# Ten dense tiles instead of fourteen among a graph kernel's destination tiles, map entries in other steps and the segment sums at the step's end

## The chip, the cores and the metric

One core of a Trainium2 chip runs the kernel. The metric is the time of one execution on the device in microseconds (us), the median of several; lower is better. The engines are TensorE (PE in the profile, PEld for its weight loads), VectorE (DVE), ScalarE (ACT), GpSimd (POOL), and SyncE (SP), which here only issues DMAs.

## The reference

Two layers of a graph network over 50000 nodes of 128 features (f32) and 12500 edges. The edges are sorted by destination, and destinations are skewed to small node numbers.

```python
h = jnp.maximum(_layernorm(x), 0.0)
neigh = segment_sum(h[src], dst, N); u = neigh + segment_sum(e_ij, dst, N)
out = relu(u @ W1 + b1) @ W2 + b2 + h                  # W1 128x512, W2 512x128
x1 = x + layernorm(out) * gamma + beta
h1 = jnp.maximum(_layernorm(x1), 0.0)
messages = silu(concat([h1[src], e], 1) @ mw1 + mb1)
aggregated = segment_sum(messages, dst, N)
y = h1 + silu(concat([h1, aggregated], 1) @ uw1 + ub1) @ uw2 + ub2
return x1 + y
```

Only nodes that are a destination get anything from an edge. For all others u and aggregated are zero, so that relu(b1) @ W2 + b2 is one constant row.

## The kernel before

**Tiles.** A tile is 896 rows (G = 7 rows for each of 128 partitions). There are 84: 14 source tiles (SRC: x gathered by the edges' source), 14 destination tiles (DST: gathered by the edges' destination) and 56 dense tiles (DENSE: consecutive nodes, which together cover all nodes as if no edge touched them). After them come 14 message groups and 14 update groups, which use stored results of the source and destination tiles and in the end scatter the destination nodes' rows over the dense output.

**Order.** `plan` (L52) writes out the order of the kinds: a first stretch of 14 source tiles with nine dense tiles between them (SRC, SRC, DENSE, SRC, SRC, DENSE, SRC, DENSE, ...), a gap of four dense tiles, then 14 pairs (DST, DENSE), then 29 dense tiles. Messages start at step MSG0 = 57 and updates at UPD0 = 73. Tiles are numbered from 0; the first destination tile is 27 and the last one 53.

**Steps.** Each engine has a function `step` that is called for s = -3 or -1 up to 93 and contains what this engine does in step s for the tiles s, s-1, s-2, ... (`is_kind(s - 5, DENSE)` asks for the kind of the tile five back). All is unrolled; within an engine the instructions run in this order and wait on semaphores. The engines' step numbers are no common clock.

- *ScalarE* (L942): waits for the chain, then h of tile s, seven activations (L952); then normalises W of tile s-2 (L983), copies h1's transposition where tile s-5 is dense (`transposed`, L972; ahead of L983 unless tile s or s+1 is a destination tile), copies e's transposition of tile s (L995) and v's of tile s-1 (L1001) for source tiles, has `hidden` (L964, relu of one of four chunks of a destination tile: chunk 2 with back -1 early, 0 with back -2, 3 with back -1 after the silu, 1 with back -2), the silu (L1020), and h1 of tile s-4 (L1037).
- *VectorE* (L1261): the chain for the three layernorms of step s-1, ten small operations (`chain`, L1224, the last at L1258 releases ScalarE's step s-1), statistics of X of tile s, then for tile s-2 the segment sum where it is a source tile (L305, out of PSUM) and the addition of the c row (L1291) or of the aggregate (L1289), then XB of tile s-1 (L1295), times gamma for s-4 (L1298), statistics of W of s-2, Z = x1 of s-4 (L1317) and its statistics, y of s-7 (L1341), the copy of h1's transposition of a destination tile s-6 (L1348), and parts of messages and updates (L476).
- *TensorE* (L1075): v's transposition of tile s-1 (L1111, behind ScalarE's copy of eT), e's of tile s (L1122), `aggregate` 2 (L1102), `hidden` 2 (L1091), y of dense tile s-6 (L1138, L1142), an update's output (L511, L515), h1's transposition of tile s-5 (L1155, L1162), `hidden` 3, `aggregate` 3, `hidden` 0, the product with UW of dense tile s-5 (L1185), an update's product (L498, L499), message products, `aggregate` 0 and 1, `hidden` 1.
- *SP* (L736) issues: x of dense tile s+3 (L743, waits for h and XB of step s-1), e (L748), masks (L757), uT (L765), stores of eT, vT and sums (L770 to L776), of h1 and x1 (L780, L783), of the output of dense tile s-8 (L793), and loads of messages and updates (L446, L454, L459).
- *GpSimd* (L857): for a source or destination tile s+3 seven indirect DMAs that gather x (L871), each about 1.3 us of its time; in a dense step of the first 27 the map from node to edge row, seven scatters (L886; the last such step does two groups); in each destination step seven reads of that map (L902), kept one step later (L929); later the messages' gathers (L922) and the scatters of the updates (L545), which wait until the dense output stores that they overwrite have landed (L540).

**Buffers** that set waits: X, W, Z and XB have four each, VT, SUM, Y and H1 two, PS[1] and PS[3] hold the hidden chunk and the aggregate in the destination stage (one each), HD keeps four hidden chunks.

Of the kernel before, what the change touches and what calls it, by code (L numbers as in the profile page):

```python
# [37 lines left out]
G = 7  # L38
# [8 lines left out]
BETWEEN = 9  # L47

# [3 lines left out]
def plan(n_edge_groups, n_dense_groups):  # L52
# [30 lines left out]
def gnn_program(nc, x, e, src_t, dst_t, prev_t, keys, after, ident, edge_no, edge_row, w1, b1, w2, b2, gamma, beta,  # L83
# [15 lines left out]
    SLOTS = {}  # L99
# [4 lines left out]
    assert max(SLOTS) < min(q for q in range(NQ) if kinds[q] == DST)  # L104
# [5 lines left out]
    def exists(q):  # L110
        return 0 <= q < NQ
# [58 lines left out]
    with ctx:  # L170
# [186 lines left out]
        zd_stored = sems("x1_dst_stored", 2)  # L357
# [75 lines left out]
        def update_sync(sp, t):  # L433
            i, n, there = update(t)
            if there:
                if n == 0:
                    for k in range(2):
                        sp.wait_ge(htd_stored[k], 16 * (NG // 2))
                        sp.wait_ge(zd_stored[k], 16 * (NG // 2))
# [286 lines left out]
        def _(sp):  # L726
# [9 lines left out]
            def step(t):  # L736
# [34 lines left out]
                if is_kind(s - 2, SRC):  # L771
# [3 lines left out]
                    sp.wait_ge(sum_done, t.at(lambda q: number(q) + 1, 2))  # L775
# [5 lines left out]
                if is_kind(s - 5, DST):  # L781
                    n = number(s - 5)
                    sp.dma_start(group_rows(zd_d, t.at(lambda q: number(q) * GR, 5)), Z[(s - 5) % 4][:]).then_inc(zd_stored[n % 2], 16)  # L783
# [58 lines left out]
            run(sp, step, -3, TICKS, loops, {0: lambda: leaders_sync(sp), MEET: meet, MEET1 + 1: meet1})  # L842

        @block.gpsimd
        def _(pool):
# [11 lines left out]
            def step(t):  # L857
                s = t.s
                if is_kind(s + 3, SRC, DST):
# [15 lines left out]
                for n in SLOTS.get(s, ()):  # L875
                    if n == 0:
                        pool.wait_ge(ready, 1)
                        pool.wait_ge(slots_cleared, 16)
                    if n >= 2:
                        pool.wait_ge(slots_set[n % 2], 16 * G * (n // 2))  # L880
                    pool.tensor_copy(MX[n % 2][:], LIX[:, n * G:(n + 1) * G]).then_inc(map_index_done, 1)
                    pool.tensor_copy(MV[n % 2][:], ROW[:, n * G:(n + 1) * G]).then_inc(map_index_done, 1)
                    pool.wait_ge(map_index_done, 2 * (n + 1))
                    take_waits(pool)
                    for u in range(G):
                        pool.indirect_dma_start(  # L886
                            out=slot_d, out_offset=bass.IndirectOffsetOnAxis(ap=MX[n % 2][:, u:u + 1], axis=0),
                            in_=MV[n % 2][:, u:u + 1], in_offset=None,
                            bounds_check=last_node, oob_is_err=False).then_inc(slots_set[n % 2], 16)
                if is_kind(s, DST):  # L890

                    n = number(s)
# [3 lines left out]
                    pool.tensor_copy(MX[n % 2][:], SRCI[:, bass.ds(t.at(lambda q: number(q) * G), G)]).then_inc(map_index_done, 1)  # L896
                    if n >= 2:
                        pool.wait_ge(slot_kept, t.at(lambda q: number(q) - 1))
                    pool.wait_ge(map_index_done, t.at(lambda q: 2 * NG + count(q, DST)))
# [26 lines left out]
                if is_kind(s - 1, DST):  # L926
                    n = number(s - 1)
                    pool.wait_ge(slots_got[n % 2], t.at(lambda q: ring(q, 16 * G), 1))
                    pool.tensor_copy(SLOT[:, bass.ds(t.at(lambda q: number(q) * G, 1), G)], MV[n % 2][:]).then_inc(slot_kept, 1)  # L929
# [469 lines left out]
```

## Time and profile before

| | us |
|---|---|
| median of 3 runs | 1213.82 |
| lowest, highest | 1211.94, 1219.68 |
| the profiled execution | 1211.17 |
| its span | 1208.6 |

The span is the time from the first to the last instruction of the profiled execution. Its rows name the engine, the kernel's line, out<-in with the program's names, and times in us. "Granted clock" (PEclk) is the mean share of TensorE's full clock. "<-issue" as a releaser means that nothing in the profile shows what was waited for.

### The profile page before, as it was taken

What the parts mean: (1) busy time and instruction counts of PE and PEld (TensorE: products, weight loads), DVE (VectorE), ACT (ScalarE), POOL (GpSimd) and SP (SyncE); (2) the same over time, 40 slices, a digit from 0 to 9 for tenths busy, and PEclk for the clock granted to TensorE, in tenths of its full rate; (3) what the DMA queues carried; (4) which work ended last, traced back from release to release, by engine and by line L of the source; (5) the groups of instructions that cost most, each with busy time, mean ns of one, the idle gap of its engine ahead of it and who ended that gap; (6) DMA issues with size and microseconds to landing.
All of it is one profiled execution on the core that took longest, in us unless ns stands there. A gap on an engine that the chain in (4) does not pass through costs nothing. (4 is left out here: it accounts for less than half of the span.)

```text
span 1208.6 us, 14254 instructions
## 1 busy us (share of the span) xinstructions
PE 792.5 (66%) x3728; PEld 510.7 (42%) x3728; DVE 937.0 (78%) x2369; ACT 896.4 (74%) x2004; POOL 748.1 (62%) x808
## 2 busy tenths in 40 slices
PE   2221444544278597878887874488888767799990
PEld 1110232322145264655565552255555334556650
DVE  3689889888997467888788879989999877677510
ACT  0376878878898487889889888699999766677540
POOL 5758586787287777677776700588886000477764
PEclk9985666666689798999999986699999989999996
DMA  5457564646332133333443334757876546676741
GB/s 151 158 165 186 143 222 153 204 162 176 130 111 58 42 112 120 126 114 116 166 141 112 103 149 144 261 172 264 293 251 234 155 181 203 224 281 234 238 168 58
DMA packets 77615, 201.84 MB, mean 167 GB/s; under 512 B 20430, under 2 KB 23367, under 8 KB 77533
## 3 DMA queue, kind: packets, MB, share of 16 engines
q1 hardware_dynamic: 57596, 174.99, 42.1%
q0 software_dynamic: 19936, 25.93, 8.2%
q8 instruction: 30, 0.49, 0.2%
q14 instruction: 53, 0.43, 0.1%
HBM read 110.54 MB, written 96.64 MB: 171 GB/s over the span
## 5 line engine op out<-in xcount | busy, mean ns | idle before, releaser
L952 ACT ACTIVATE work<-x_in,minus_mean_rstd,rstd 128x128 f32<-128x128 f32 x588 | 235.0, 482 | 121.1 <-DVE minus_mean_rstd L1258 121.0
L871 POOL DMA_INDIRECT x_in<-in_x,gather_index x196 | 218.7, 1116 | 60.0 <-issue 60.0
L1037 ACT ACTIVATE h<-x,minus_mean_rstd,rstd 128x128 f32<-128x128 f32 x588 | 234.8, 486 | 0.0
L983 ACT ACTIVATE work<-work,minus_mean_rstd,rstd 128x128 f32<-128x128 f32 x588 | 234.7, 483 | 0.0
L1185 PE MATMUL ps<-h1T,UW 128*128 128x512 f32 x224 | 122.7, 679 | 122.6 <-ACT h1T L972 122.4
L293 DVE BATCH_NORM_STATS2 stats<-x_in 128x6 f32<-128x256 f32 x336 | 141.1, 424 | 28.7 <-DMA x_in<-in_x,gather_index 28.7
L1341 DVE TENSOR_TENSOR y<-ps,x 128x896 f32<-128x896 f32 x56 | 60.6, 1082 | 114.6 <-PE ps L1142 101.0
L886 POOL DMA_INDIRECT slot_of_node_scratch<-map_value,map_index x98 | 123.1, 1256 | 27.8 <-issue 27.8
L922 POOL DMA_INDIRECT msg_h<-h_dst_scratch,gather_index x98 | 121.2, 1236 | 27.9 <-issue 27.9
L902 POOL DMA_INDIRECT map_value<-slot_of_node_scratch,map_index x98 | 111.6, 1139 | 33.1 <-issue 33.1
L293 DVE BATCH_NORM_STATS2 stats<-work 128x6 f32<-128x256 f32 x336 | 125.9, 415 | 0.0
L1091 PE MATMUL ps<-uT,W 128*128 128x512 f32 x224 | 102.1, 581 | 31.7 <-ACT hidden L964 31.7
L293 DVE BATCH_NORM_STATS2 stats<-x 128x6 f32<-128x256 f32 x336 | 119.2, 417 | 2.9
L1185 PEld LDWEIGHTS ps<-h1T,UW 128*128 128x128 f32 x224 | 45.9, 227 | 178.1 <-ACT h1T L972 142.4
L1111 PE MATMUL ps<-ident,work 128*128 128x128 f32 x98 | 24.6, 429 | 131.8 <-ACT hidden L995 131.8
L1142 PEld LDWEIGHTS ps<-UW,silu 128*128 128x128 f32 x784 | 97.7, 194 | 15.9 <-issue 1.8
L1138 PE MATMUL ps<-h,ident 128*128 128x512 f32 x224 | 103.9, 588 | 0.0
L1142 PE MATMUL ps<-UW,silu 128*128 128x128 f32 x784 | 97.4, 277 | 0.0
L1298 DVE TENSOR_TENSOR work<-work,gamma_row 128x896 f32<-128x896 f32 x84 | 91.0, 1083 | 4.8 <-ACT work L983 4.7
L1102 PE MATMUL ps<-W,hidden 128*128 128x128 f32 x784 | 93.5, 277 | 0.0
L972 ACT COPY h1T<-ps 128x896 f32<-128x896 f32 x56 | 49.8, 890 | 57.4 <-PE ps L1155 35.9
L1102 PEld LDWEIGHTS ps<-W,hidden 128*128 128x128 f32 x784 | 89.7, 192 | 5.2 <-issue 5.2
(131 smaller groups left out, 1476.5 us busy)
## 6 DMA issues: line engine op xcount, KB each, us to landing
x_in<-in_x SPq DMA_DIRECT2D x56, 448.0 KB, 4.6
out<-y SPq DMA_DIRECT2D x56, 448.0 KB
same_key_row<-same_key_scratch SPq DMA_DIRECT2D x22, 448.0 KB, 6.2
sumT_scratch<-sumT SPq DMA_DIRECT2D x22, 448.0 KB, 5.1
uT<-sumT_scratch SPq DMA_DIRECT2D x22, 448.0 KB, 5.4
e_in<-in_e SPq DMA_DIRECT2D x14, 448.0 KB, 5.3
eT_scratch<-hidden SPq DMA_DIRECT2D x14, 448.0 KB, 3.2
vT_scratch<-vT SPq DMA_DIRECT2D x14, 448.0 KB, 3.7
```

Source lines behind the costliest of these rows:

```text
L293: return dve.bn_stats(st[:, which, 2 * j:2 * j + 2, :].rearrange("p t k -> p (t k)"), paired(rows, j))
L871: pool.indirect_dma_start(out=X[(s + 3) % 4][:, u, :], out_offset=None, in_=x, in_offset=bass.IndirectOffsetOnAxis(ap=IX[n % 2][:, u:u + 1 ...
L886: pool.indirect_dma_start(out=slot_d, out_offset=bass.IndirectOffsetOnAxis(ap=MX[n % 2][:, u:u + 1], axis=0), in_=MV[n % 2][:, u:u + 1], i ...
L902: pool.indirect_dma_start(out=MV[n % 2][:, u:u + 1], out_offset=None, in_=slot_d, in_offset=bass.IndirectOffsetOnAxis(ap=MX[n % 2][:, u:u ...
L922: pool.indirect_dma_start(out=MH[n % 4][:, u, :], out_offset=None, in_=hd_d, in_offset=bass.IndirectOffsetOnAxis(ap=IX[n % 2][:, u:u + 1], ...
L952: ins = act.activation(W[s % 4][:, u, :], X[s % 4][:, u, :], ACT.Relu, bias=nb[:, 0, u:u + 1], scale=rs[:, 0, u:u + 1])
L983: ins = act.activation(W[(s - 2) % 4][:, u, :], W[(s - 2) % 4][:, u, :], ACT.Identity, bias=nb[:, 1, u:u + 1], scale=rs[:, 1, u:u + 1])
L1037: ins = act.activation(H1[q % 2][:, u, :], Z[q % 4][:, u, :], ACT.Relu, bias=nb[:, 2, u:u + 1], scale=rs[:, 2, u:u + 1])
L1102: ins = pe.matmul(PS[3][:, u * P:(u + 1) * P], HD[:, c, u * P:(u + 1) * P], W2[:, c, :], start=False, stop=(c == HC - 1), skip_group_check ...
L1138: pe.matmul(PS[2][:, lo:hi], ID[:], flat(H1[(s - 6) % 2])[:, lo:hi], start=False, stop=False, skip_group_check=True)
L1142: ins = pe.matmul(PS[2][:, u * P:(u + 1) * P], S1[n % 2][:, u, :], U2[:], start=False, stop=True, skip_group_check=True)
L1185: ins = pe.matmul(PS[0][:, lo:hi], UW[:, 0, :], flat(HT[number(s - 5) % 2])[:, lo:hi], start=True, stop=True)
```

## The change

It changes the order of the tiles: the gap has five dense tiles (GAP) and ten dense tiles (BEYOND) are spread among the 14 destination tiles, so four times two destination tiles follow each other; 32 dense tiles follow. The order from tile 28 is D D d D d D D d D d D d D D d D d D D d D d D d (D destination, d dense). MSG0 becomes 54 and UPD0 70; the last destination tile is 50. GpSimd's map entries (SLOTS) and map reads (GETS) move into steps without a gather, and the entries stand ahead of the gather in the code. The segment sum of a source tile moves to the end of VectorE's step and reads ScalarE's copy VT instead of PSUM; in that step the chain's last operations come before the c row's addition. The sum's store moves one SP step later. `hidden(3, -1)` on ScalarE moves ahead of `hidden(0, -2)`. TensorE's first aggregate waits for the destination tile before, which can now be the neighbour.

```diff
+BEYOND = 10
+GAP = 5
...
-    gap = [DENSE] * 4
-    second = [DST, DENSE] * n_edge_groups
-    rest = [DENSE] * (n_dense_groups - between - n_edge_groups - 4)
+    gap = [DENSE] * GAP
+    second = []
+    for n in range(n_edge_groups):
+        second.append(DST)
+        second += [DENSE] * ((n + 1) * BEYOND // n_edge_groups - n * BEYOND // n_edge_groups)
+    rest = [DENSE] * (n_dense_groups - between - BEYOND - GAP)
...
-    for q in range(NQ):
-        if kinds[q] == DENSE and len(SLOTS) < NG - 1:
-            SLOTS[q] = [len(SLOTS)]
-    SLOTS[max(SLOTS)].append(NG - 1)
+    free = [q for q in range(FIRST_DST - 1) if kinds[q + 3] == DENSE]
+    SLOTS = {q: [] for q in free}
+    for n in range(NG):
+        SLOTS[free[max(n - (NG - len(free)), 0)]].append(n)
+    free = [q for q in range(FIRST_DST - 1, MSG0) if kinds[q + 3] == DENSE and q not in SLOTS]
+    GETS = dict(zip(free, range(NG)))
...
# SP
-                    sp.wait_ge(sum_done, t.at(lambda q: number(q) + 1, 2))
+                if is_kind(s - 3, SRC):
+                    n = number(s - 3)
+                    sp.wait_ge(sum_done, n + 1)
                     sp.dma_start(sum_d[0, n], SUM[n % 2][:]).then_inc(sum_stored[n % 2], 16)
...
# ScalarE
                         act.wait_ge(vt_stored[n % 2], t.at(lambda q: ring(q) - 16, 1))
+                        act.wait_ge(sum_done, n - 1)
                     act.copy(VT[n % 2][:], PSV[n % 2][:, 0:GR]).then_inc(vt_out, 1)
...
+                if is_kind(s + 1, DST):
+                    hidden(3, -1)
                 if is_kind(s + 2, DST):
                     hidden(0, -2)
...
-                if is_kind(s + 1, DST):
-                    hidden(3, -1)
                 if is_kind(s + 2, DST):
                     hidden(1, -2)
...
# TensorE
-                            pe.wait_ge(g_done, t.at(lambda q: q - 1, back))
+                            pe.wait_ge(g_done, 1 + max(q for q in range(s - back) if kinds[q] == DST))
...
-                        pe.wait_ge(sum_done, t.at(lambda q: number(q) - 1))
...
# VectorE
+                late = is_kind(s - 2, SRC)
+                if exists(s - 2) and not late:
+                    add_rows()
                 chain(t, 7)
...
                 chain(t, 8)
+                if late:
+                    if exists(s - 4):
+                        x1_rows()
+                    chain(t, 9)
+                    if exists(s - 4):
+                        x1_stats()
+                    add_rows()
...
+                if is_kind(s - 2, SRC):
+                    n = number(s - 2)
+                    dve.wait_ge(vt_out, n + 1)
+                    dve.wait_ge(mask_in[n % 2], t.at(ring, 2))
...
+                    segment_sums(dve, n, MSUM[0:2], MMASK[0:2], VT[n % 2][:]).then_inc(sum_done, 1)
                 update_vector(dve, t)
```

`add_rows` holds L1289 and L1291 with their waits (in a late step it also waits for vt_done), `x1_rows` L1317 and `x1_stats` its statistics. x1's store of a destination tile gets four semaphores instead of two, and SP's meeting point after the source stage moves one step later.

## Rows read from the trace of the kernel before

**Rows 1.** busy times by stretch: window, length, PE, PEld, DVE, ACT, POOL, PEclk, DMA, GB/s
```profile
39.20:337.50 298.30, 108.07 (x412) 75.18 (x413) 256.70 (x647) 223.52 (x527) 202.65 (x216) 0.65 0.56 172
337.50:719.80 382.30, 312.91 (x1622) 205.28 (x1621) 299.25 (x789) 318.02 (x699) 264.76 (x292) 0.95 0.32 108
719.80:945.40 225.60, 169.83 (x737) 103.91 (x737) 214.69 (x518) 205.21 (x460) 137.90 (x126) 0.88 0.66 229
```

**Rows 2.** timeline of ScalarE, source tiles: start, us, instruction, [idle before <-releaser]
```profile
206.89 2.80 ACT L952 ACTIVATE work<-x_in,minus_mean_rstd,rstd 128x128 f32<-128x128 f32 x7 [4.98 <-DVE minus_mean_rstd L1258]
...
220.78 2.80 ACT L952 ACTIVATE work<-x_in,minus_mean_rstd,rstd 128x128 f32<-128x128 f32 x7 [4.11 <-DVE minus_mean_rstd L1258]
...
226.98 0.88 ACT L1001 COPY vT<-ps 128x896 f32<-128x896 f32 x1
...
231.42 2.79 ACT L952 ACTIVATE work<-x_in,minus_mean_rstd,rstd 128x128 f32<-128x128 f32 x7
```

**Rows 3.** the waits: who waited for whom, us in total, times, longest
```profile
DVE sumT L305 <- issue: 32.3, 13, 4.4
...
DVE stats L293 <- DMA x_in<-in_x,gather_index: 28.7, 3, 17.0
```

**Rows 4.** timeline of ScalarE over one steady pair of the destination stage
```profile
511.07 2.80 ACT L952 ACTIVATE work<-x_in,minus_mean_rstd,rstd 128x128 f32<-128x128 f32 x7 [1.04 <-DVE minus_mean_rstd L1258]
...
524.31 2.79 ACT L952 ACTIVATE work<-x_in,minus_mean_rstd,rstd 128x128 f32<-128x128 f32 x7
...
535.29 2.80 ACT L952 ACTIVATE work<-x_in,minus_mean_rstd,rstd 128x128 f32<-128x128 f32 x7 [1.02 <-DVE minus_mean_rstd L1258]
```

**Rows 5.** timeline of ScalarE, starts of ticks of the update stage
```profile
1026.87 2.79 ACT L952 ACTIVATE work<-x_in,minus_mean_rstd,rstd 128x128 f32<-128x128 f32 x7
...
1061.34 2.79 ACT L952 ACTIVATE work<-x_in,minus_mean_rstd,rstd 128x128 f32<-128x128 f32 x7
...
1075.88 2.79 ACT L952 ACTIVATE work<-x_in,minus_mean_rstd,rstd 128x128 f32<-128x128 f32 x7
```

**Rows 6.** timeline of VectorE: a segment sum, and the first of a step's chain
```profile
215.07 2.08 DVE L305 TENSOR_TENSOR_SCAN sumT<-same_key_row,sumT,ps 128x896 f32<-128x896 f32 x1 [2.39 <-issue]
...
529.33 0.17 DVE L1242 TENSOR_SCALAR chain<-stats 128x21 f32<-128x21 f32 x1
```

**Rows 7.** the page's costliest groups, GpSimd: busy, mean ns of one | idle before
```profile
L886 POOL DMA_INDIRECT slot_of_node_scratch<-map_value,map_index x98 | 123.1, 1256 | 27.8 <-issue 27.8
```

**Rows 8.** timelines of TensorE and ScalarE, one early destination step
```profile
425.93 4.96 PE L1102 MATMUL ps<-W,hidden 128*128 128x128 f32 x42
...
430.05 2.79 ACT L952 ACTIVATE work<-x_in,minus_mean_rstd,rstd 128x128 f32<-128x128 f32 x7
...
436.79 1.67 PE L1091 MATMUL ps<-uT,W 128*128 128x512 f32 x4
...
438.50 1.01 ACT L964 ACTIVATE hidden<-ps,B 128x896 f32<-128x896 f32 x1 [2.16 <-PE ps L1091]
...
445.10 2.79 ACT L952 ACTIVATE work<-x_in,minus_mean_rstd,rstd 128x128 f32<-128x128 f32 x7
```

**Rows 9.** timelines of SP's queue and TensorE, one update step; DMA landing of the sum's tile
```profile
1013.77 0.33 SPq L743 DMA_DIRECT2D x_in<-in_x  x1
...
1016.12 0.69 SPq L454 DMA_DIRECT2D same_key_row<-sumT_scratch  x1
...
DMA to landing us min/median/max: 5.1/6.6/9.5
...
1022.68 1.10 PE L498 MATMUL ps<-vT,UW 128*128 128x512 f32 x2 [2.44 <-issue]
```

**Rows 10.** timeline of VectorE, the last two additions of y
```profile
1170.23 1.09 DVE L1341 TENSOR_TENSOR y<-ps,x 128x896 f32<-128x896 f32 x1 [9.23 <-PE ps L1142]
...
1180.46 1.09 DVE L1341 TENSOR_TENSOR y<-ps,x 128x896 f32<-128x896 f32 x1 [6.18 <-PE ps L1142]
```

**Rows 11.** timeline of GpSimd, ahead of its last scatter
```profile
1188.22 0.18 POOL L416 TENSOR_TENSOR sink<-ones 1x1 f32<-1x1 f32 x1 [0.24 <-POOL gather_index L537]
```

More of the change, by code:

```diff
@@ L98, in gnn_program @@
     TICKS = max(UPD0 + NG + 7, NQ + 9)
-    SLOTS = {}
-    for q in range(NQ):
-        if kinds[q] == DENSE and len(SLOTS) < NG - 1:
-            SLOTS[q] = [len(SLOTS)]
-    SLOTS[max(SLOTS)].append(NG - 1)
-    assert max(SLOTS) < min(q for q in range(NQ) if kinds[q] == DST)
+    FIRST_DST = kinds.index(DST)
+    free = [q for q in range(FIRST_DST - 1) if kinds[q + 3] == DENSE]
[4 more added lines that the diff above has]
+    GETS = dict(zip(free, range(NG)))
+    assert len(GETS) == NG
     LAST_DST = max(q for q in range(NQ) if kinds[q] == DST)
@@ L438, in update_sync @@
                         sp.wait_ge(htd_stored[k], 16 * (NG // 2))
-                        sp.wait_ge(zd_stored[k], 16 * (NG // 2))
+                    for k in range(4):
+                        sp.wait_ge(zd_stored[k], 16 * ((NG - k + 3) // 4))
                 if n >= 4:
@@ L840, in meet1 @@
                 sums_sync(sp, 1)
-            run(sp, step, -3, TICKS, loops, {0: lambda: leaders_sync(sp), MEET: meet, MEET1 + 1: meet1})
+            run(sp, step, -3, TICKS, loops, {0: lambda: leaders_sync(sp), MEET + 1: meet, MEET1 + 1: meet1})
         @block.gpsimd
@@ L858, in step @@
                 s = t.s
+                for n in SLOTS.get(s, ()):
+                    if n == 0:
+                        pool.wait_ge(ready, 1)
+                        pool.wait_ge(slots_cleared, 16)
+                    if n >= 2:
+                        pool.wait_ge(slots_set[n % 2], 16 * G * (n // 2))
+                    pool.tensor_copy(MX[n % 2][:], LIX[:, n * G:(n + 1) * G]).then_inc(map_index_done, 1)
+                    pool.tensor_copy(MV[n % 2][:], ROW[:, n * G:(n + 1) * G]).then_inc(map_index_done, 1)
+                    pool.wait_ge(map_index_done, 2 * (n + 1))
+                    take_waits(pool)
+                    for u in range(G):
+                        pool.indirect_dma_start(
+                            out=slot_d, out_offset=bass.IndirectOffsetOnAxis(ap=MX[n % 2][:, u:u + 1], axis=0),
+                            in_=MV[n % 2][:, u:u + 1], in_offset=None,
+                            bounds_check=last_node, oob_is_err=False).then_inc(slots_set[n % 2], 16)
                 if is_kind(s + 3, SRC, DST):
@@ L874, in step @@
                             bounds_check=last_node, oob_is_err=False).then_inc(x_gathered[n % 2], 16)
[L875 to L892, printed above, removed]
+                if s in GETS:
+                    n = GETS[s]
                     if n == 0:
@@ L1305, in step @@
                         stats = pair_stats(dve, ST[s % 2], 1, W[(s - 2) % 4], j)
[L1306 to L1321 removed]
+                    if not late:
+                        if j == 0:
+                            chain(t, 9)
+                        if j == 3 and exists(s - 4):
+                            x1_rows()
+                if not late and exists(s - 4):
+                    stats = x1_stats()
                 if stats is not None:
```

68 lines of the change are left out of this document (33 added, 35 removed).

## The prediction

> I read the profile in this order: the busy times by stretch, the waits, and then the timelines of ScalarE, VectorE, TensorE and the DMA queues over single steps. A **tick** here is the time from ScalarE's first L952 activation of one tile to that of the next; the 84 tiles give the ticks 0 to 83, and the first begins at 39.2 us.
>
> **What bounds the kernel now.** No engine is full in any stretch: VectorE is 86% busy in the first (ticks 0 to 24), ScalarE and TensorE 83 and 82% in the second (25 to 53, destination tiles) and VectorE 95% in the third [rows 1]. The time is a sum of ticks, each set by a chain through several in-order engines. Source stage: a source tile's tick takes 13.9 us, a dense one's 10.6 [rows 2]. VectorE waits in front of the segment sum, 32.3 us over 13 sums [rows 3], for TensorE's transposition that follows ScalarE's copy of eT. Destination stage: a steady pair (destination, dense) takes 13.2 + 11.0 = 24.2 us [rows 4]; before the steady state VectorE waits for gathered rows, 17.0 us at one place [rows 3], since GpSimd issues a gather, map entries or map reads in one step, or behind one another. Thirteen pairs, one destination tick and two plain ones would be 13 x 24.2 + 13.3 + 20.6 = 348.5 us; the stretch has 382.3 [rows 1], so these waits, with what they delay, cost 34. Update stage: ticks of 17.2 us while x is still loaded, 13.2 after that [rows 5].
>
> **The change, part by part.** NQ stays 84. Ticks 51 to 69 after are what 54 to 72 were (plain tiles, then message tiles), so they keep their 225.6 us [rows 1]. Three parts differ.
>
> *A, ticks 0 to 24: sum at the step's end.* The sum now reads VT in SBUF; L305's forms with an SBUF source and those with PSUM take the same 2.1 us, so that moves nothing. What matters is the new wait, vt_out. ScalarE copies vT of tile q in its step q+1, behind seven activations of L952, the copy of h1T (where tile q-4 is dense), seven of L983 and the copy of eT. The copy at 226.98 + 0.88 ends 7.1 us after its tick's start at 220.78 [rows 2]. VectorE has only x1's statistics, the c row and work's statistics to do after it released that tick, about 4 to 5 us, so it stands still 2 to 3 us. Behind it on the in-order engine are the sum (2.0 us) and the next step's part up to minus_mean_rstd: 5.9 us from 529.33 to ScalarE's start at 535.29 [rows 4, 6]; in a late step 5.65, as the c row (1.08) and a piece of statistics leave and x1's addition (1.07) enters. So the tick behind a source tile takes 7.1 + 0.05 + 2.0 + 5.9 = 15.1 us where the next tile is dense, 14.8 where it is a source tile (no h1T copy, but eT's). The other dense-following ticks have no wait left: VectorE's own work, some 10.0 instead of 10.6. Five tiles (three source, two dense): 14.8 + 2 x 15.1 + 2 x 10.0 = 65.0, against 3 x 13.9 + 2 x 10.6 = 62.9. Four such fives give +8; the first sum no longer stands before tick 1, which gives back some 2 to 3. **A: +6.** Bounds: if the wait went wholly and nothing came, -34 (its 32.3 and a little for the sums with another releaser); if every tick took 15.1, +16. I take the value near the copy's row.
>
> *B, ticks 25 to 50, 26 for 29.* Map entries: each GpSimd step now issues seven indirect DMAs at most (but the first), 7 x (1.26 + 0.28) = 10.8 us [rows 7], below nearly every tick's length, and a gather has three ticks. The 34 us of late gathers go. SP's one sum store moves a step later; nobody waits for it before the uT loads. But ten dense tiles among fourteen put four pairs of destination tiles side by side and shift which tile is five and six back. Before, a destination step had a destination tile six back, so TensorE's y product always fell into the dense step. Now it falls into seven destination steps, ahead of the hidden product for the tile two on. The trace has one such tick: 430.05 to 445.10, 15.05 us; ScalarE waits 2.16 us for hidden, as TensorE has y (from the end of the block at 430.9 to 436.79: y, a transposition and one aggregate of 1.65 us) first [rows 8].
> Count, with s the step's tile: (1) a destination tile next, dense five back, not two on: ScalarE's chain 2.7 + 0.9 + 2.7 + 0.8 + 1.7 (TensorE's UW product behind h1T) + 0.9 + 2.7 = 12.4, eight times; with y in the same step I take 13.5 for two of them: 101.4. (2) Destination tile with y: 7 x 15.05 = 105.4. (3) Ticks in front of a side-by-side pair do four hidden chunks. HD chunk 0 of the second tile waits for aggregate 0 of the first, which TensorE issues after that tile's hidden product and UW: 8.0 to the third chunk, 5.2 of TensorE (hidden 1.6, UW 1.6, bias and aggregate 2.0), 0.9, then 2.1 (the last hidden product), 0.9 and 2.7 = 19.8, three times, and 17.5 where h1T is missing: 77. (4) First of a pair with y, 11.6 twice, plus 3 once, where y's addition waits for an out store queued on SP behind h1's; second of a pair, kept by g_done, 13.0 twice: 52. (5) Ticks 25, 26 and 50: 10, 11.5, 10.5 = 32. Sum 368, against 382.3: **B: -14.** Bounds: at the old pace, 10 pairs x 24.2, four destination ticks at 13.2 and 2 or 3 plain ones, 315 to 319, that is -65; from the other side +20 if late gathers stay. The value rests on the one row of this form.
>
> *C, the end: three more dense tiles over the update.* Updates start at tick 70 instead of 73; SP loads x until its step 80 in both. An update's sum load stands on SP behind that x load, which waits for the step's h (issue 1013.77), and behind the out store; issued at 1016.12, it lands after 6.6 us, TensorE's product begins at 1022.68 [rows 9], ScalarE's silu and the next tick come behind it. So the ticks with an x load and a scatter cost 17.2 (34.5 us for two), those with neither gate 13.2 [rows 5]. Eight gated ticks become eleven: + 3 x 17.2 = 51.7. In the tail TensorE has nothing but the update beside dense tiles; the last two Y additions are 10.2 apart [rows 10] against 13.3 where update products run. Now the products end at step 84, so the steps 85 to 88 take 10.2 + 3 x 7.5 (seven H1 activations 2.8, h1T 0.9, silu 1.0, TensorE's two products 2.7: from the durations in [rows 2, 8]) and the steps 83 to 88 sum to 59 instead of 76.5: -17.3. Last, GpSimd's last scatter, which began at 1188.22 when both its predecessor and tile 83's store were through [rows 11], now waits for that store alone: -1. **C: +33.4.** Bounds: +20 (moved ticks at 13.2), +45.
>
> Sum: 1208.6 + 6 - 14 + 33.4 = 1234; around the span lay 2.6 us, so 1236.6 against the profiled 1211.2. On the median shown, 1213.8, the same 25.4 make **1239**; I say 1238. A measurement tells about 1% from no change here.
>
> **A rule weighed.** In the stretch of source tiles, where TensorE is 36% busy, its granted clock is 0.65, between the levels 1.2 and 2.4 GHz; in the destination stretch at 82% it is 0.95, nearly all at 2.4 [rows 1]. The Trainium skill, "TensorE: Matmul & The Clock Gate", section "Part 1: The HAM clock gate", says that the array's clock is halved after it has idled and comes back after sustained work; the trace agrees. By it, B could run its chains at the lower level, which speaks against a stage with more gaps (rival 4).
>
> **Rivals.**
> 1. *Faster:* the destination stage keeps its old pace; y in a destination step is absorbed, four hidden chunks fit. For it: ScalarE's work is 11.1 us a tick; against it: the 2.16 us wait [rows 8]. B is then -67 to -64: 1238 - 51 = 1187. It decides from B under 343 us (382.3 less A's and C's 39.4).
> 2. *Within 1%:* the moved update ticks cost 14 rather than 17 (-9), and half of (3) is hidden (-10): 1219. For it: the 14.5 us of tick 80; against: 34.5 us for two.
> 3. *Faster through A:* the vt_out wait is hidden, A = -34: 1198. Against it: 7.1 us to the copy's end.
> 4. *Slower by the clock:* TensorE's chains in B at the lower level. The eleven ticks of (2) and (3) with about 10 us, half of it exposed: +55, 1293. Against: the granted clock 0.88 at 75% busy [rows 1]; B would have about 70%.
> 5. *The change doesn't do what it says:* gathers are late still, for GpSimd's map entries now come first in a step: +34, 1272. Against: 23 steps x 11 us are less than the ticks' sum.
>
> **Numbers.** Chances: forecast 0.55 (own range 1222 to 1258), rival 1 0.10, rival 2 0.22, rival 3 0.05, rivals 4 and 5 0.04 each. Range 1205 to 1268, which leaves rivals 1 and 3 and most of 4 out. Slower by over 1% (above 1226): 0.52 + 0.08 = 0.60; within: 0.22 + 0.03 = 0.25; faster: 0.15.
>
> **What would show it.** A: VectorE's sums wait 1 to 3 us for vT L1001, ticks behind source tiles 14.3 to 15.1. B: no wait over 5 us for gathered rows; four ticks of 17 to 20 with ScalarE waiting for hidden's buffer, destination ticks near 15. C: eleven ticks of 15 to 17.5 before those of 13.2; three steps of 7.5 at the end, and GpSimd waiting for out<-y before its last scatter. Wrong: a steady destination pair at 24, or vT copied by the time VectorE comes.

## The result and the profile after

The changed kernel takes **1266.99 us** (median of 4 runs, 1261.68 to 1276.95) against 1214.11 for the kernel before on the same chip (4 runs): ratio **1.0434**, 95% interval 1.0397 to 1.0471. Slower, as forecast, but by 4.3% where 2% was forecast (1238); the range, up to 1268, barely holds it, and the forecast's own narrower one, 1222 to 1258, does not. The profiled execution took 1266.28 us, its span is 1264.0.

Cut at the same ticks as the forecast (ScalarE's first activation, L961 now, of a tile), the parts of four kernels whose numbers recur below are, in us:

| kernel | A, ticks 0 to 24 | B, destination stage | M, 19 ticks | update, to tick 83 | from there to the end |
|---|---|---|---|---|---|
| before | 298.3 | 382.4 (29 ticks) | 225.5 | 157.0 (10) | 106.3 |
| after | 314.9 | 393.5 (26 ticks) | 225.4 | 205.5 (13) | 85.7 |
| before with map edits alone | 299.0 | 367.0 (29) | 225.9 | 157.3 (10) | 106.2 |
| after with sum load early | 315.0 | 404.8 (26) | 223.9 | 171.7 (13) | 85.8 |

So A is +16.6 (forecast +6), B +11.1 (forecast -14), M 0 (0), C +48.5 - 20.6 = +27.9 (+33.4): +55.4 in all, where the forecast had +25.4.

The windows that answer to [rows 1] (length; busy PE, PEld, DVE, ACT, POOL; PEclk; DMA share; GB/s; their bounds lie up to 1 us behind those of the ticks):

```profile
39.20:354.30 315.10, 114.66 (x413) 77.95 (x413) 257.44 (x646) 224.56 (x528) 258.70 (x239) 0.60 0.53 161
354.30:748.40 394.10, 314.55 (x1547) 203.89 (x1547) 267.69 (x704) 290.01 (x633) 240.25 (x267) 0.91 0.31 102
```

VectorE has as much to do in the first stretch as before (257 us) and the stretch is 17 us longer. In the second, TensorE works 314.6 us for 1547 matmuls, where it was 312.9 for 1622, and its granted clock is 0.91 instead of 0.95.

One source tile's tick in A, on ScalarE and VectorE, answering to [rows 2, 6]:

```profile
228.58 2.80 ACT L961 ACTIVATE work<-x_in,minus_mean_rstd,rstd 128x128 f32<-128x128 f32 x7 [5.07 <-DVE minus_mean_rstd L1269]
...
234.77 0.88 ACT L1011 COPY vT<-ps 128x896 f32<-128x896 f32 x1
...
243.65 2.80 ACT L961 ACTIVATE work<-x_in,minus_mean_rstd,rstd 128x128 f32<-128x128 f32 x7 [4.34 <-DVE minus_mean_rstd L1269]
```

```profile
235.69 2.08 DVE L312 TENSOR_TENSOR_SCAN sumT<-same_key_row,sumT,vT 128x896 f32<-128x896 f32 x1 [3.34 <-ACT vT L1011]
```

The copy of vT ends 7.07 us after the tick's start, VectorE has stood still 3.34 us for it, and the tick is 15.07. The waits, answering to [rows 3]:

```profile
DVE sumT L312 <- ACT vT L1011: 43.9, 14, 3.9
...
DVE stats L300 <- DMA x_in<-in_x,gather_index: 19.4, 4, 7.6
```

The sum waits longer than before (43.9 us over 14 sums; it was 32.3 over 13), now for ScalarE. The longest wait for gathered rows is no longer in the destination stage, but in tick 4:

```profile
94.49 0.43 DVE L300 BATCH_NORM_STATS2 stats<-x_in 128x6 f32<-128x256 f32 x1 [7.65 <-DMA x_in<-in_x,gather_index]
```

and GpSimd shows why: two groups of map entries (the first begins at 53.93, the second at 65.84) stand ahead of the gather, whose first DMA goes out at 78.94.

```profile
53.93 0.51 POOL L875 COPY map_index<-leader_index 128x7 int32<-128x7 int32 x1
...
65.84 1.32 POOL L875 COPY map_index<-leader_index 128x7 int32<-128x7 int32 x1
...
77.84 0.23 POOL L889 COPY gather_index<-src_index 128x7 int32<-128x7 int32 x1
...
78.94 1.46 POOL L896 DMA_INDIRECT x_in<-in_x,gather_index  x1 [0.51 <-issue]
```

A four-hidden tick of B (one in which ScalarE does four hidden chunks; 455.54 to 477.42, 21.88 us), ScalarE, then TensorE, with two rows of the next tick:

```profile
455.54 2.79 ACT L961 ACTIVATE work<-x_in,minus_mean_rstd,rstd 128x128 f32<-128x128 f32 x7
...
470.81 1.01 ACT L973 ACTIVATE hidden<-ps,B 128x896 f32<-128x896 f32 x1 [7.20 <-PE ps L1112]
...
477.42 2.79 ACT L961 ACTIVATE work<-x_in,minus_mean_rstd,rstd 128x128 f32<-128x128 f32 x7
```

```profile
459.28 1.77 PE L1101 MATMUL ps<-uT,W 128*128 128x512 f32 x4
463.76 3.21 PE L1101 MATMUL ps<-uT,W 128*128 128x512 f32 x4 [2.71 <-ACT hidden L973]
466.81 1.67 PE L1196 MATMUL ps<-h1T,UW 128*128 128x512 f32 x4
...
488.07 0.92 PE L418 MATMUL ps<-bias_parts,ones 3*128 3x512 bf16 x2 [3.59 <-DVE work L1291]
488.92 7.38 PE L1112 MATMUL ps<-W,hidden 128*128 128x128 f32 x42
```

ScalarE's third hidden chunk waits 7.20 us for the aggregate. On the way TensorE stood still for 2.71 us, and the four hidden matmuls behind that take 3.21 us, where the four at 459.28 took 1.77 and the four of the same size for UW, right behind, 1.67. Behind an idle of 3.59 us, 42 aggregate matmuls take 7.38 us, where 42 took 4.96 before [rows 8]. The granted clock of these stretches (PEclk, the third number from the end) is 1.00, 0.54 and 0.65:

```profile
459.28:461.05 1.77, 1.77 (x5) 0.68 (x4) 1.70 (x9) 1.77 (x6) 1.47 (x2) 1.00 0.13 37
463.76:466.97 3.21, 3.21 (x5) 1.64 (x6) 3.21 (x9) 0.00 (x0) 2.61 (x2) 0.54 0.15 42
488.92:496.30 7.38, 7.38 (x45) 7.38 (x45) 5.12 (x13) 5.50 (x14) 2.24 (x3) 0.65 0.99 350
```

So TensorE runs at the lower of its two clock levels for nearly all of the 3.21 us and for a good part of the 7.38, a few microseconds at a time.

The update's ticks, answering to [rows 5] (ScalarE; two gated ticks, then free ones), and the end, answering to [rows 10, 11]:

```profile
1072.04 2.79 ACT L961 ACTIVATE work<-x_in,minus_mean_rstd,rstd 128x128 f32<-128x128 f32 x7
1090.33 2.79 ACT L961 ACTIVATE work<-x_in,minus_mean_rstd,rstd 128x128 f32<-128x128 f32 x7
1105.87 2.79 ACT L961 ACTIVATE work<-x_in,minus_mean_rstd,rstd 128x128 f32<-128x128 f32 x7
...
1151.83 2.80 ACT L961 ACTIVATE work<-x_in,minus_mean_rstd,rstd 128x128 f32<-128x128 f32 x7
1165.06 2.80 ACT L961 ACTIVATE work<-x_in,minus_mean_rstd,rstd 128x128 f32<-128x128 f32 x7
```

```profile
1232.50 1.09 DVE L1365 TENSOR_TENSOR y<-ps,x 128x896 f32<-128x896 f32 x1 [6.49 <-PE ps L1151]
1240.04 1.09 DVE L1365 TENSOR_TENSOR y<-ps,x 128x896 f32<-128x896 f32 x1 [6.44 <-PE ps L1151]
```

```profile
1243.74 0.18 POOL L423 TENSOR_TENSOR sink<-ones 1x1 f32<-1x1 f32 x1 [14.68 <-DMA out<-y]
```

Eleven ticks lie between 14.5 and 19.5 us (18.29 and 15.54 here), then they are 13.23; the last additions of y are 7.54 us apart, and GpSimd waits for out<-y before its last scatter.

### The profile page after: what moved, and what is told of

Read it like the earlier page. It is cut to its first block and busy times, and to the rows that moved or that the text cites. A ratio compares the mean times of both kernels' runs of the same rounds, so it can differ in the third digit from the quotient of the medians.

```text
span 1264.0 us, 14268 instructions
## 1 busy us (share of the span) xinstructions
PE 822.9 (65%) x3728; PEld 524.5 (41%) x3728; DVE 938.8 (74%) x2369; ACT 898.7 (71%) x2004; POOL 782.4 (62%) x808
## 5 line engine op out<-in xcount | busy, mean ns | idle before, releaser
L961 ACT ACTIVATE work<-x_in,minus_mean_rstd,rstd 128x128 f32<-128x128 f32 x588 | 234.9, 483 | 109.4 <-DVE minus_mean_rstd L1269 109.4
L896 POOL DMA_INDIRECT x_in<-in_x,gather_index x196 | 235.2, 1200 | 61.8 <-issue 61.8
L931 POOL DMA_INDIRECT msg_h<-h_dst_scratch,gather_index x98 | 131.7, 1344 | 27.9 <-issue 27.9
L880 POOL DMA_INDIRECT slot_of_node_scratch<-map_value,map_index x98 | 130.0, 1327 | 27.8 <-issue 27.8
L1101 PE MATMUL ps<-uT,W 128*128 128x512 f32 x224 | 111.0, 623 | 53.3 <-ACT hidden L973 53.3
L911 POOL DMA_INDIRECT map_value<-slot_of_node_scratch,map_index x98 | 108.2, 1104 | 32.9 <-issue 32.9
L973 ACT ACTIVATE hidden<-ps,B 128x896 f32<-128x896 f32 x56 | 56.2, 1003 | 80.8 <-PE ps L1101 54.7
L1147 PE MATMUL ps<-h,ident 128*128 128x512 f32 x224 | 108.0, 608 | 0.0
L1112 PEld LDWEIGHTS ps<-W,hidden 128*128 128x128 f32 x784 | 96.2, 202 | 8.6 <-issue 6.7
L1164 PE MATMUL ps<-ident,h 128*128 128x128 f32 x392 | 60.9, 302 | 59.6 <-ACT h L1047 59.5
L1112 PE MATMUL ps<-W,hidden 128*128 128x128 f32 x784 | 99.6, 287 | 0.0
```

Of the source, the lines that this page charges most:

```text
L880: pool.indirect_dma_start(out=slot_d, out_offset=bass.IndirectOffsetOnAxis(ap=MX[n % 2][:, u:u + 1], axis=0), in_=MV[n % 2][:, u:u + 1], i ...
L896: pool.indirect_dma_start(out=X[(s + 3) % 4][:, u, :], out_offset=None, in_=x, in_offset=bass.IndirectOffsetOnAxis(ap=IX[n % 2][:, u:u + 1 ...
L911: pool.indirect_dma_start(out=MV[n % 2][:, u:u + 1], out_offset=None, in_=slot_d, in_offset=bass.IndirectOffsetOnAxis(ap=MX[n % 2][:, u:u ...
L931: pool.indirect_dma_start(out=MH[n % 4][:, u, :], out_offset=None, in_=hd_d, in_offset=bass.IndirectOffsetOnAxis(ap=IX[n % 2][:, u:u + 1], ...
L961: ins = act.activation(W[s % 4][:, u, :], X[s % 4][:, u, :], ACT.Relu, bias=nb[:, 0, u:u + 1], scale=rs[:, 0, u:u + 1])
L1101: ins = pe.matmul(PS[1][:, lo:hi], W1[:, c * P:(c + 1) * P], UT[number(s - back) % 2][:, lo:hi], start=True, stop=True)
```

## The experiments

Ratios are against the kernel before, measured on the same chip as the run (1210.76 us for runs 1 to 4, 1214.50 for 5 to 8, 1215.18 for 9 to 12), with 95% intervals. Parts are named as above and, like all ticks, are those of the one execution that was profiled.

**1. The sum at the step's end alone.** The kernel before, with the change's VectorE, ScalarE, TensorE and SP edits for the sum, and a gap of five dense tiles.

```diff
-    gap = [DENSE] * 4
+    gap = [DENSE] * 5
...
-                        dve.wait_ge(vt_done, t.at(lambda q: number(q) + 1, 2))
...
-                        segment_sums(dve, n, MSUM[0:2], MMASK[0:2], PSV[n % 2][:, 0:GR]).then_inc(sum_done, 1)
...
+                if is_kind(s - 2, SRC):
+                    n = number(s - 2)
+                    dve.wait_ge(vt_out, n + 1)
```

> The kernel before with nothing but the segment sums moved to the end of VectorE's step (and a gap of five dense tiles instead of four, which the later store of the sum needs; 28 dense tiles follow the pairs). Theory (the moved sum costs time: VectorE waits 3.3 us for ScalarE's vT copy and the tick behind a source tile takes 15 us instead of 13.9): ticks 0 to 24 are longer by 5 to 9 us than before, the whole 1217 to 1224. Rival (the changed kernel's first stretch is longer only through the late gather at tick 4, and the moved sum itself gives time back): 1180 to 1208.

Measured: 1223.17 us, 1.0093 (1.0062 to 1.0124), within the theory. A is 307.2 us, +8.9. What the sum's place costs in A is near the forecast's +6, not the +16.6 of the whole change.

**2. The old order.** The changed kernel with fourteen dense tiles among the destination tiles.

```diff
-BEYOND = 10
+BEYOND = 14
```

> The changed kernel with 14 dense tiles among the destination tiles again (map entries and sums as changed, gap of five). Theory (the order costs nearly all: four side-by-side pairs, y in destination steps, three more dense tiles over the update): first stretch as in the changed kernel (+17), late gathers gone in the second (-30 to -34), rest as before: 1192 to 1204. Rival (map entries and sum cost the 4%, the order little): above 1235.

Measured: 1217.67 us, 1.0048 (1.0030 to 1.0067). That is 49 us below the changed kernel, but not all of it is the order's. With fourteen dense tiles among the destination tiles GpSimd has one more step without a gather, so no step does two groups of map entries any more, tick 4 is 14.85 us for 22.59, and A is 307.1 us where 315 was expected. The rest is B, 382.6 for 393.5, and the update with the end, 264.8 for 291.2. The time is also some 14 us above what was expected: no wait for gathered rows over 0.74 us is left in B, and yet 30 ticks take 382.6 us. The early pairs stay at 12.63 + 15.94 = 28.57 us, not 24.2.

**3. The sum back in mid-step.** The changed kernel with its sum, and the sum's waits, where they were before.

```diff
-                if is_kind(s - 3, SRC):
-                    n = number(s - 3)
-                    sp.wait_ge(sum_done, n + 1)
+                    sp.wait_ge(sum_done, t.at(lambda q: number(q) + 1, 2))
...
+                        segment_sums(dve, n, MSUM[0:2], MMASK[0:2], PSV[n % 2][:, 0:GR]).then_inc(sum_done, 1)
```

> The changed kernel with the segment sum back in the middle of VectorE's step, out of PSUM. Theory: the ticks behind source tiles fall from 15.0 to 13.9 and the rest stays, 6 to 17 us less than the changed kernel: 1250 to 1261. Rival (the moved sum was a gain that other parts hide): 1275 or more.

Measured: 1256.54 us, 1.0348 (1.0309 to 1.0388), within the theory. A is 296.2 us, 18.7 less than after: the sum's late place costs the 8.9 of run 1, and the stall of tick 4, 7.8 (run 9), comes only together with it. The other 2 are this trace's own: three of its ticks are 13.1 us, not 13.9.

**4. The map entries and reads alone.** The kernel before with GpSimd's entries in steps without a gather, the reads likewise.

```diff
+    free = [q for q in range(FIRST_DST - 1) if kinds[q + 3] == DENSE]
+    SLOTS = {q: [] for q in free}
+    for n in range(NG):
+        SLOTS[free[max(n - (NG - len(free)), 0)]].append(n)
...
+                if s in GETS:
+                    n = GETS[s]
```

> The kernel before with only the map entries and map reads moved into steps without a gather. Theory: the waits for late gathers at the first destination tiles (17.0 and 4.3 us and what follows them, 34 us worked out) go; a new one of up to 8 us comes at tick 4, where two groups of entries now stand ahead of a gather: 1180 to 1192. Rival (something else sets those ticks, the first y products or the output's store): 1205 to 1216.

Measured: 1198.34 us, 0.9888 (0.9844 to 0.9933): faster by about 1%, less than expected and not as little as the rival said. The new stall expected at tick 4 did not come (a wait of 0.36 us). B falls from 382.4 to 367.0, -15.4, not -34. The tick with the 17.0 us wait [rows 3] goes from 28.67 to 15.05 and two behind it fall by 1.3 each; those around them stay at 13.5 and 15.06, since in the first pairs y falls into the destination step, whatever GpSimd does.

**5. TensorE's y behind the hidden product.** The changed kernel, with y moved behind hidden chunk 0 in destination steps.

```diff
+                if not is_kind(s, DST):
+                    y_product()
...
                 if is_kind(s + 2, DST):
                     hidden(0, -2)
+                if is_kind(s, DST):
+                    y_product()
```

> The changed kernel with TensorE's y product of the tile six back put behind hidden 0 and aggregate 3 in destination steps. Theory (in destination steps y stands in front of the hidden product that ScalarE waits for): the seven ticks of 15.9 us fall to 14.3 or 14.5, and the stretch of ticks 25 to 50 by 8 to 12 us: 1255 to 1259. Rival (the wait is for the buffers of hidden, whatever stands ahead): no change, within 3 us of the changed kernel.

Measured: 1307.98 us, 1.0781 (1.0720 to 1.0842): 41 us slower than the changed kernel, all in B (437.7). The tick from 623.68 to 640.97 us, on ScalarE and then on VectorE:

```profile
629.27 1.01 ACT L973 ACTIVATE hidden<-ps,B 128x896 f32<-128x896 f32 x1
634.52 1.01 ACT L973 ACTIVATE hidden<-ps,B 128x896 f32<-128x896 f32 x1 [4.24 <-PE ps L1101]
...
640.97 2.80 ACT L961 ACTIVATE work<-x_in,minus_mean_rstd,rstd 128x128 f32<-128x128 f32 x7 [2.76 <-DVE minus_mean_rstd L1275]
```

```profile
633.02 1.09 DVE L1371 TENSOR_TENSOR y<-ps,x 128x896 f32<-128x896 f32 x1 [7.23 <-PE ps L1152]
634.02 1.08 DVE L1378 COPY h1T_dst<-ps 128x896 f32<-128x896 f32 x1
```

The first hidden chunk is early now, without a wait, but the second stands behind y, and VectorE stands still for 7.23 us ahead of its addition of y (3.40 in the same tick of the changed kernel). The edit assumed that nobody waits for y. Behind y's addition in VectorE's queue stands the chain that releases ScalarE's next tick. This tick grew by 1.5 us only; 24.5 of the 44 us lie in the ticks behind four-hidden ones, 28, 33 and 45. In the first of them the same wait is

```profile
413.95 1.09 DVE L1371 TENSOR_TENSOR y<-ps,x 128x896 f32<-128x896 f32 x1 [21.87 <-PE ps L1152]
```

and over the stretch VectorE waits 141.2 us for TensorE's y, where it waited 81.8. Theory and rival both missed.

**6. Aggregate 0 ahead of hidden 0.** The changed kernel, in the four-hidden steps only.

```diff
+                four = is_kind(s + 1, DST) and is_kind(s + 2, DST)
+                if four:
+                    aggregate(0, -1)
                 if is_kind(s + 2, DST):
                     hidden(0, -2)
```

> The changed kernel with TensorE's aggregate 0 put ahead of hidden 0 in the four steps that do four hidden chunks. Theory (ScalarE waits up to 7.2 us for aggregate 0 to free hidden's chunk 0, and TensorE stands idle ahead of it): the four ticks of 18.9 to 21.9 us fall by 3 to 4 each: 10 to 16 us less than the changed kernel, 1251 to 1257. Rival (the four ticks are set by ScalarE's own 13.6 us and by gathers): within 4 us of it.

Measured: 1266.57 us, 1.0454 (1.0388 to 1.0521); the total shows nothing. In the trace the four ticks fall from 20.53, 21.88, 18.89 and 20.41 to 18.99, 18.16, 17.60 and 18.89 (-8.1 together, as B: 385.5 for 393.5), and the wait of 7.20 us is 1.92:

```profile
463.04 1.01 ACT L973 ACTIVATE hidden<-ps,B 128x896 f32<-128x896 f32 x1 [1.92 <-PE ps L1101]
```

So the chain named for (3) is there, but 8 us is within what B varies by from execution to execution: it took 393.5 us after, 400.6 in run 3 and 404.8 in run 7, where no edit touches its steady ticks. The test of the total is inconclusive, and the 10 to 16 us expected did not come. The four ticks themselves tell more: together they are 81.7, 85.4, 88.0 and 84.5 us in the four traces without this edit (after, runs 3, 7 and 9), and 73.6 and 78.1 in the two with it (runs 6 and 10).

**7. The update's sum load one step early.** The changed kernel; SP issues it ahead of the x load that it stood behind.

```diff
-            i, n, there = update(t, 2)
+            i, n, there = update(t, 1)
...
                 sp.dma_start(UA[n % 4], sum_d[1, i]).then_inc(ua_in[n % 4], 16)
+            i, n, there = update(t, 2)
+            if there:
```

> The changed kernel with SP's load of an update's sums issued one step earlier. Theory (the ticks 70 to 80 wait for a load that stands on SP behind the x load of its step): they fall from 16.3 to 13.3 or 14, 25 to 33 us less than the changed kernel: 1234 to 1242. Rival (the DMA engines are full there and the landing sets the time): less than 8 us.

Measured: 1240.30 us, 1.0205 (1.0148 to 1.0261), as the theory said. The update's ticks are 13.2 us almost from the first; the 13 take 171.7 us for 205.5. The gate of C is this one load's place in SP's queue.

**8. The repair on the old order.** The kernel before with the map edits of run 4 and the load of run 7.

> The kernel before with the map entries moved and the update's sum load one step earlier. Theory: what the map gave alone (-12 to -15) and 7 to 8 gated ticks at 13.3 instead of 16.3, -20 to -24: 1174 to 1180. Rival (DMA bound update stage): 1190 to 1198.

Measured: **1174.10 us, 0.9657** (0.9606 to 0.9709), as expected, and faster than both kernels. A, B and M are those of run 4, the update 135.0 for 157.0.

**9. No two groups of entries in one step ahead of a gather.** The changed kernel, with the double step in the gap.

```diff
-        SLOTS[free[max(n - (NG - len(free)), 0)]].append(n)
+        SLOTS[free[n if n < NG - 5 else n - (NG - len(free))]].append(n)
```

> The changed kernel with GpSimd's two groups of map entries in one step moved from the first dense step to the first dense step of the gap, behind which four more steps issue no gather. Nothing else differs. Theory (the wait of 7.65 us for gathered rows in tick 4, behind a gather issued 25 us late, comes from two groups of entries ahead of it on GpSimd): tick 4 falls from 22.6 to 15.1 us, ticks 0 to 24 from 314.9 to 307.3 together, the rest stays; 1257 to 1262 us against 1267, a ratio near 1.037. Rival (the stall goes with the early ticks of the later sum and moves on to the next gather): ticks 0 to 24 stay within 2 us of 315 and the time at 1265 to 1269.

Measured: 1266.01 us, 1.0437 (1.0395 to 1.0480); no gain that can be told in the total. The step is nonetheless as the theory said: tick 4 is 14.85 and A 307.1 us (-7.8). Two dozen ticks later about as much is given back:

```profile
370.98 0.43 DVE L300 BATCH_NORM_STATS2 stats<-x_in 128x6 f32<-128x256 f32 x1 [9.47 <-DMA x_in<-in_x,gather_index]
```

The gap's steps are 10 us long, a group of entries takes GpSimd some 13 (273.66 to 287.10, first DMA to first DMA), and with six groups there the destination tiles' first gather comes late: ticks 26 and 27 take 40.9 us for 33.9. So each had a half: the theory in A, where the rival saw no change, and the rival in that a stall moved on to the next gather that had no slack, and in the total. B as a whole is 393.5 us all the same, as its other 24 ticks are 7.1 us shorter in this trace, with a higher granted clock (see below).

**10 to 12. What the order itself costs.** The changed kernel with the edits of runs 3, 6, 7 and 9 together, and ten, twelve and fourteen dense tiles among the destination tiles (`BEYOND = 10`, `12`, `14`).

> What is left of the change when its other costs are taken out: the changed kernel's order with ten dense tiles among the destination tiles, the sum in the middle of the step as before, the two groups of map entries in the gap, the update's sum load one step early, and aggregate 0 ahead of hidden 0 in four-hidden steps. Theory (side-by-side destination tiles and three dense tiles more behind them cost by themselves): ticks 0 to 24 about 296, the destination stage 386 to 392, eleven ticks of 13.2 in the update, 1200 to 1214 us, which is 28 to 38 above the kernel with the old order and the same repairs (1174). Rival (the order is cheap, and only the sum and the sum load cost): 1174 to 1190 us.

> As the run with ten dense tiles among the destination tiles, with twelve. Theory (each side-by-side pair costs the same, through its own ticks): halfway between the runs with ten and fourteen, 1189 to 1196 us. Rival (the cost is one lump, such as TensorE's clock or the first gathers): within 4 us of one of the two.

> As the run with ten dense tiles among the destination tiles, with fourteen, so that no two destination tiles stand side by side; the gap keeps five dense tiles. Theory: it is the best kernel so far with one dense tile more in the gap, which lets one more y product fall into a destination step (+3 to 4 us) and takes one update tick out (-13.2 and a plain tick of 11 in its place): 1173 to 1180 us. Rival (the other parts of the change, such as four semaphores for the stores of x1, cost something too): 1185 us or more.

| BEYOND | us | ratio (95%) | B (ticks) | PEclk | update | end |
|---|---|---|---|---|---|---|
| 10 | 1210.37 | 0.9961 (0.9937 to 0.9985) | 390.9 (26) | 0.833 | 171.4 | 85.7 |
| 12 | 1190.24 | 0.9818 (0.9771 to 0.9864) | 385.0 (28) | 0.868 | 146.3 | 96.5 |
| 14 | 1184.34 | 0.9755 (0.9719 to 0.9790) | 383.4 (30) | 0.879 | 118.5 | 119.6 |

(PEclk is the mean over the span.) Ten against fourteen is 26 us: the order costs by itself, with the other edits' costs taken out. Of the parts, only 7.5 us of it show in B, though with four ticks fewer; the update and the end together take 257.1 us against 238.1, 19 more. But the two steps are not alike, 6 and 20 us. From fourteen to twelve, B hardly grows and the update's 27.8 us more are mostly given back at the end (-23.1). From twelve to ten, B grows by 5.9, the update by 25.1, and the end gives back 10.8 only. Ten fell into its expected band, and so did its parts, but for A (298.3 for 296). Twelve fell into its band too, but by luck: halfway would have been 1197, and neither the theory of equal pairs nor the rival's one lump fits 6 and 20. Fourteen came 4 us above its band (1173 to 1180), just short of the rival's. Its parts put the miss in the end: an update tick taken out (-16.5 against run 8) comes back as 13.0 there. Between run 8 and fourteen stand the fifth tile of the gap, ScalarE's earlier `hidden(3, -1)` and the four semaphores for x1's stores, together 10 us; no run separates them.

## Why the forecast came out as it did

**A, +16.6 for +6.** The mechanism and its ticks were as worked out: 15.07 and 14.86 behind source tiles (15.1 and 14.8 forecast), 10.06 without a wait (10.0). The sum's move alone is +8.9 (run 1). Missing was the other edit's effect in the same stretch: the change puts two groups of map entries into the first dense step. The forecast noted this step as the exception ("but the first") and looked no further. The stall is +7.8 (run 9). Run 3, with the sum in mid-step, has the same double step and a wait of 0.48 us:

```profile
72.84 1.07 POOL L894 DMA_INDIRECT x_in<-in_x,gather_index  x1 [0.46 <-issue]
...
84.77 0.43 DVE L300 BATCH_NORM_STATS2 stats<-x_in 128x6 f32<-128x256 f32 x1 [0.48 <-DMA x_in<-in_x,gather_index]
```

VectorE asks for the rows at 84.3 there and at 86.8 after, so the earlier first ticks (3.2 us, forecast 2 to 3) are not the reason. GpSimd is, for the greater part: it begins the gather at 78.94 after and at 72.84 in run 3, and the rows are there 15.6 us and 11.9 us behind that. From 50 to 92 us one indirect DMA takes it 1.14 us on average, against 1.29 after, and run 1, which has the late sum and no double step, shows 1.28. Why its DMAs take longer beside the late sums is not shown.

**B, +11.1 for -14: the step that failed.** The 26 ticks sum to 393.5 us, not 368. By the forecast's own classes: (1) 107.4 for 101.4; (2) 113.4 for 105.4; (3) 81.7 for 77; (4) 53.5 for 52; (5) 37.4 for 32. No class is new; all are longer than their chains were priced. Six traces have this order (after, runs 3, 6, 7, 9 and 10). The shortest that each tick takes in any of them (for the four ticks that the edit of run 6 shortens, in the other four) sum to 380.4 us. So some 12.6 us were missing from the prices with nothing late, and 13.1 more come and go. What the traces show:

- Prices, 12.6 us. A dense tick and the destination tick with y behind it share TensorE: when the first is shorter, y begins later in the second. The changed kernel has 12.63 + 15.94 = 28.57 for a pair with y in both ticks (28 and 29, 30 and 31), run 4 has 13.51 + 15.06 = 28.57, and the trace before 13.79 + 15.05 (ticks at 416.3 and 430.1). These two pairs the forecast had right (13.5 + 15.05), as it took the longer first tick there. For the five pairs with y in the second tick alone it set ScalarE's best chain, 12.4, beside the same 15.05, the good half of each: 27.45. Their shortest is 12.62 + 15.81 = 28.43, 5.0 us over five pairs. The four ticks of (3) are at least 80.2 us, 3.3 more than priced. Tick 50 is a destination tick with y like those of (2), but stood in (5) at 10.5: it is never under 13.46, and (5) is 3.9 short.
- TensorE's clock, most of the 13.1 us. For the same 784 aggregate matmuls it was busy 99.6 us instead of 93.5, for the same 224 hidden ones 120.5 instead of 111.4:

```profile
L1112 PE MATMUL ps<-W,hidden 128*128 128x128 f32 x784 | 99.6, 287 | 0.0
L1101 PE MATMUL ps<-uT,W 128*128 128x512 f32 x112 | 68.4, 696 | 53.3 <-ACT hidden L973 53.3
L1101 PE MATMUL ps<-uT,W 128*128 128x384 f32 x112 | 52.1, 551 | 0.0
```

  The rows of before for the same are

```profile
L1102 PE MATMUL ps<-W,hidden 128*128 128x128 f32 x784 | 93.5, 277 | 0.0
L1091 PE MATMUL ps<-uT,W 128*128 128x512 f32 x112 | 63.9, 654 | 31.7 <-ACT hidden L964 31.7
L1091 PE MATMUL ps<-uT,W 128*128 128x384 f32 x112 | 47.5, 508 | 0.0
```

  Its idle time ahead of the hidden product grew from 31.7 to 53.3 us, in pieces like the 2.71 above, with slow matmuls behind. That is 15 us more work in the stretch. What it costs shows in one pair of ticks, 37 and 38, first in the changed kernel and then in run 7, whose B has the same code (columns as in [rows 1]):

```profile
537.02:551.22 14.20, 10.31 (x30) 5.61 (x31) 10.39 (x30) 11.66 (x26) 9.11 (x10) 0.67 0.21 61
551.22:569.15 17.93, 14.97 (x84) 10.45 (x83) 10.20 (x26) 10.09 (x25) 7.23 (x8) 0.98 0.38 132
```

```profile
541.83:554.45 12.62, 9.62 (x45) 5.93 (x46) 10.40 (x30) 11.66 (x26) 7.77 (x8) 0.86 0.23 64
554.45:570.26 15.81, 12.85 (x69) 8.33 (x67) 10.20 (x25) 10.09 (x25) 8.55 (x11) 1.00 0.44 154
```

  The pair is 32.13 us at clocks 0.67 and 0.98, and 28.43 at 0.86 and 1.00. Ticks 32, 34, 35, 37, 38, 40, 42 and 49, which are 11.2 us above their shortest after, all have a lower granted clock than where they are shortest. Tick 26 adds 1.4 by a wait for gathered rows. Over all of B, ticks 26 and 27 left out because gathers are late there in some traces:

| trace | PEclk in B | TensorE busy in B | the other 24 ticks |
|---|---|---|---|
| run 9 | 0.92 | 310.8 | 352.6 |
| after | 0.91 | 314.9 | 359.6 |
| run 3 | 0.89 | 323.7 | 368.1 |
| run 7 | 0.88 | 325.0 | 368.3 |

  No run sets the clock, so this is read from traces and not tested, but the code of these ticks is the same in all four. The rule weighed in the forecast (the Trainium skill, "TensorE: Matmul & The Clock Gate", "Part 1: The HAM clock gate": a halved clock after idling) shows here at the scale of one wait inside a step and not of a whole stage (0.54 behind an idle of 2.71 us), and not behind every such wait. Rival 4, at 0.04, had too low a chance and, at 55 us, too high a price.
- The 34 us for late gathers, which the forecast said would go, were not theirs. It was the difference of B from 28 ticks at a steady pace. Run 4 takes the lateness out and gains 15.4; of the other 19 some 13 belong to the first four pairs, where the gap's dense tiles stand six back and put y into two destination steps (which the forecast said never happened before), and the rest to ticks 25 and 26 and to two ticks of 14.93 for 13.24. This did not enter the sum of 368 directly, but it hid that before also had these ticks, and that the same kind of tick multiplies under the new order.

In terms of edits, B is -15.4 for the map entries and +26.5 for the order, the fifth gap tile and the rest of the change together (367.0 to 393.5, with three ticks fewer).

**C, +27.9 for +33.4.** The mechanism held in each of its signs: eleven ticks before those of 13.23, three steps of 7.5 at the end, GpSimd waiting for out<-y. The gated tick was too dear: eleven of them sum to 179.0 us, 16.3 each, not 17.2, and the update grew by 48.5 for 51.7. The trace before had this price: its eight gated ticks average 16.3 too, and the forecast took two of the dearest (17.34 and 17.13) for all. The end gives 20.6 for 18.3. Run 7 shows the gate itself: 33.8 us of the update are SP's order.

**M, 0 for 0**, held. The errors sum to 10.6 + 25.1 - 5.5 = 30, the whole distance between forecast and result. Rival 5 gave nearly the measured time, for a cause that the trace after has only in part: late rows cost 7.8 us at tick 4, in A, and no wait for them in B is over 3.02 us, where the rival booked 34.

## What to carry to other kernels

Price two neighbouring steps that share an engine as one piece, from a row that has both; the best of each does not occur together. When a stretch costs more than its steady pace, the surplus belongs to the first long wait in the profile only if the ticks without that wait are at the steady pace. Before reordering tiles, look at what stands at the head of each in-order queue: the two edits that paid here (1174 us) moved one DMA issue ahead of a load that waits, and GpSimd's side work into steps with no gather to delay, and left the order alone.

## What the hardware showed that was not expected

- TensorE's granted clock falls towards its lower level for a few microseconds behind single idles of 2.6 to 3.6 us, within a stage in which it is 80% busy: 0.54 and 3.21 for 1.67 us (four hidden matmuls), 0.65 and 7.38 for 4.96 (42 aggregate ones). The kernel before has it too: behind an idle of 2.60 us ahead of the UW product at 590.07, the four hidden matmuls that followed took 3.00 us at a clock of 0.55, and that tick is 14.93 us where its like are 13.24. But behind an idle of 2.63 us ahead of the same product at 517.40 the clock stayed at 1.00 and they took 1.67. One and the same chain thus has two prices, and a tick's length is not settled by its wait.
- With that, B varied by 11 us between executions whose code differs elsewhere (393.5 to 404.8), which is as much as some of the edits under test. For such an edit the ticks that it touches told more than the total did.
- GpSimd's issue of one indirect DMA has no fixed time either: most take about 1.0 us, some up to 2.5, and the average from 50 to 92 us is 1.14 us with the sums in mid-step (run 3) and 1.29 with them at the step's end.
